# A graph-attention kernel: each group's last message tile made on ScalarE, and the transposes moved behind the sixth tile's addition

### What does this kernel compute?

```python
h = jax.nn.leaky_relu(feat @ W.T + b, negative_slope=NEG_SLOPE)
h = h.reshape(N, NUM_HEADS, OUT_DIM)
e_src = jnp.sum(h * w_att_src, axis=-1)
e_dst = jnp.sum(h * w_att_dst, axis=-1)
e = jax.nn.leaky_relu(e_src[src] + e_dst[dst], negative_slope=NEG_SLOPE)
m = jax.ops.segment_max(e, dst, num_segments=N)
ex = jnp.exp(e - m[dst])
s = jax.ops.segment_sum(ex, dst, num_segments=N)
a = ex / s[dst] * dist
msg = h[src] * a[:, :, None]
out = jax.ops.segment_sum(msg, dst, num_segments=N)
...
x = x + _L0_gnn_ref(_layernorm(x, axis=-1), edge_attr_8, src, dst, ...)
x = x + _L0_ffn_ref(_layernorm(x, axis=-1)[None], ...)[0]
```

### What does the change do?

The last of the seven message tiles is left out of the vector engine's list. The vector engine makes that tile's eight coefficients a second time, in SBUF, and ScalarE makes the tile by eight products of 64 values, each with one head's coefficient as its scale. In ScalarE's list they stand behind the exponentials and ahead of the copy of the sums of group u - 2. TensorE's transposes for group u + 4 go from ahead of group u's additions to behind its sixth addition.

```diff
+        last_coef = sb("w_last_coef", [P, 2, HEADS])
...
# vector engine, messages(g)
+                    if g >= 2:
+                        dve.wait_ge(d["last_msg"], HEADS * (g - 1))
+                    nc.vector.tensor_tensor(by_half(last_coef[:, g % 2, :]), row_heads(gathered[:, s, GROUP - 1, :]),
+                                            by_half(keep["dist"][:, (g + 1) * GROUP - 1, :]), ALU.mult
+                                            ).then_inc(d["last_coef"], 1)
                     dve.wait_ge(d["coef"], g + 1)
-                    for j in range(GROUP):
+                    for j in range(GROUP - 1):
...
# tensor engine, add_up(g)
-                        pe.wait_ge(d["msg"], g * GROUP + j + 1)
+                        if j < GROUP - 1:
+                            pe.wait_ge(d["msg"], g * (GROUP - 1) + j + 1)
+                        else:
+                            pe.wait_ge(d["last_msg"], HEADS * (g + 1))
                         add_tile(g, j, j == 0, j == GROUP - 1).then_inc(d["sums"], 1)
...
+                        if j == 5:
+                            stage(g + 4, transpose)
...
                     if u < 0:
                         stage(u + 2, at_edges)
-                    stage(u + 4, transpose)
+                        stage(u + 4, transpose)
                     stage(u, add_up)
...
# scalar engine
+                def last_messages(g):
+                    j = GROUP - 1
+                    act.wait_ge(d["last_coef"], g + 1)
+                    for h in range(HEADS):
+                        values = row_values(gathered[:, g % S, j, :])[:, h // (HEADS // 2), h % (HEADS // 2), :]
+                        nc.scalar.activation(values, values, ACT.Copy, scale=last_coef[:, g % 2, h:h + 1]
+                                             ).then_inc(d["last_msg"], 1)
...
                 for u in rounds(5, 2):
                     stage(u, exps)
+                    stage(u, last_messages)
                     stage(u - 2, evacuate)
                     stage(u + 3, turn_member)
                     front(u)
                     unit_steps(u)
```

More of the change, by code:

```diff
@@ L849, in attend_windows @@
         s_win = [sem(f"w_window_loaded{i}") for i in range(M)]
-        names = ("member member_t memberT edge_dst at_dst raised shift score leaky diff ex coef msg sums evac").split()
+        names = ("member member_t memberT edge_dst at_dst raised shift score leaky diff ex coef last_coef msg last_msg sums evac").split()
         d = {k: sem("w_" + k) for k in names}
```

### Where does the old version spend its time?

The page is one execution under the profiler, slowest core; times in us unless marked ns, Lnnn a source line. Parts: engine busy times, 40 slices in busy tenths (PEclk is TensorE's granted clock), DMA queues, the critical chain, the costliest instruction groups (busy, mean ns, idle before and its releaser), DMA issues. The chain is left out here.

```text
span 1386.1 us, 20443 instructions
## 1 busy us (share of the span) xinstructions
PE 1181.8 (85%) x5787; PEld 792.9 (57%) x5787; DVE 1076.4 (78%) x2703; ACT 464.3 (33%) x1020; POOL 915.2 (66%) x968
## 2 busy tenths in 40 slices
PE   7999953988888888887899799899899898984995
PEld 3444423876676666666766576665666556771332
DVE  3798884977777777778976997888896969973851
ACT  5676731211111111111332232332324231314872
POOL 2766776777777777777777777777777656714410
PEclk9999975999999999999999999999999999996987
DMA  6886746888888888889888888898988787835522
GB/s 222 283 266 217 231 155 188 246 245 244 240 244 248 237 245 243 242 230 307 245 244 291 233 282 285 238 322 239 295 264 290 220 270 202 269 103 192 192 86 75
DMA packets 148839, 324.65 MB, mean 234 GB/s; under 512 B 44574, under 2 KB 44958, under 8 KB 148719
## 3 DMA queue, kind: packets, MB, share of 16 engines
q0 software_dynamic: 63136, 209.02, 51.6%
q1 hardware_dynamic: 85583, 114.26, 24.6%
HBM read 268.35 MB, written 54.61 MB: 233 GB/s over the span
## 5 line engine op out<-in xcount | busy, mean ns | idle before, releaser
L183 POOL DMA_INDIRECT gathered<-table_h,k_src x784 | 747.8, 954 | 264.6 <-issue 171.7
L1148 PE MATMUL bank<-gathered,member 128*121 128x260 f32 x3136 | 778.4, 398 | 19.4 <-DVE gathered L1039 19.2
L1148 PEld LDWEIGHTS bank<-gathered,member 128*121 128x121 f32 x3136 | 569.5, 189 | 153.8 <-issue 51.1
L1039 DVE TENSOR_TENSOR gathered<-gathered,bank 128x512 f32<-128x512 f32 x784 | 478.7, 681 | 3.8
L1235 ACT ACTIVATE gathered<-w_diff 128x56 f32<-128x56 f32 x112 | 27.7, 247 | 528.9 <-DVE w_diff L1026 514.0
L536 PE MATMUL bank<-k_x_ahead,xT 128*128 128x512 f32 x392 | 171.6, 599 | 5.7 <-DMA xT<-in_xT 4.8
L342 POOL TENSOR_TENSOR k_agg_ahead<-hrow,w_both 128x512 f32<-128x512 f32 x98 | 123.5, 1283 | 73.2 <-DVE edst L378 51.2
L1132 PE MATMUL bank<-w_ident,member 128*121 128x128 bf16 x784 | 70.6, 232 | 116.1 <-DVE member L995 101.6
L1132 PEld LDWEIGHTS bank<-w_ident,member 128*121 128x121 bf16 x784 | 58.5, 142 | 153.7 <-DVE member L995 108.0
L536 PEld LDWEIGHTS bank<-k_x_ahead,xT 128*128 128x128 f32 x392 | 74.5, 192 | 102.8 <-issue 92.6
L995 DVE TENSOR_TENSOR member<-bank,k_rel 128x847 f32<-128x847 f32 x112 | 115.4, 1032 | 0.0
(11 more groups left out here) (209 smaller groups left out, 991.9 us busy)
## 6 DMA issues: line engine op xcount, KB each, us to landing
table_agg<-summed SPq DMA_DIRECT2D x111, 243.8 KB
table_h<-hrow SPq DMA_DIRECT2D x49, 260.0 KB, 2.3
xt<-in_x SPq DMA_DIRECT2D x49, 256.0 KB, 4.0
xT<-in_xT SPq DMA_DIRECT2D x49, 256.0 KB, 4.2
gathered<-table_h,k_src POOLq DMA_INDIRECT x784
k_x_ahead<-in_x SPq DMA_DIRECT2D x11, 1024.0 KB, 10.8
k_agg_ahead<-table_agg SPq DMA_DIRECT2D x9, 1040.0 KB, 10.0
out<-gathered SPq DMA_DIRECT2D x7, 1024.0 KB, 4.2
```

The source lines that it names most:

```text
L183: pool.indirect_dma_start(out=keep["gathered"][:, g % SLOTS, j, :], out_offset=None, in_=t["h"][:, :], in_offset=bass.IndirectOffsetOnAxis ...
L1039: nc.vector.tensor_tensor(values, values, by_half(coef[:, j * HEADS:(j + 1) * HEADS]).unsqueeze(3) .to_broadcast([P, 2, HEADS // 2, HD]), ...
L1148: last = nc.tensor.matmul(sums_of(g)[:, a, :], member[:, g % M, j, :], gathered[:, g % S, j, a * HALF:(a + 1) * HALF], start=start, stop=stop)
```

### What were the times without the change?

| | before |
|---|---|
| median of three executions | 1388.02 us |
| the profiled execution, its own time | 1388.11 us |
| its span in the trace | 1386.1 us |
| TensorE products, busy | 1181.8 us (85%) |
| VectorE, busy | 1076.4 us (78%) |
| ScalarE, busy | 464.3 us (33%) |
| GpSimd, busy | 915.2 us (66%) |
| issuing a gather on GpSimd (L183), 784 of them | 747.8 us, 954 ns each |
| a message tile on VectorE (L1039), 784 of them | 478.7 us, 681 ns each |
| mean granted TensorE clock | 0.944 |

### Did it help?

The edit cost 2.4% of the run time.

The changed kernel takes 1420.62 us, the median of eight executions (1415.84 to 1424.0), where the kernel before took 1388.21 us in executions taken beside it (1383.15 to 1388.82): a ratio of 1.0241, with a 95% interval of 1.0223 to 1.0258. It is slower by 32 us.

A forecast was written before the change was run, and what follows sets the result against it. GpSimd's issue of gathers was taken to set the pace until about 1050 us; after that 12 rounds at 1.5 us cost 18 us, less 4 us saved: 14 us more, 1402 us, range 1385 to 1421 us.

The forecast's parts named there:

- The direction: Whole kernel: slower; chance of slower by over 0.5% 0.68, within 0.5% 0.22, faster by over 0.5% 0.1.
- the ring: Late rounds with unit steps: exponentials, coefficients, TensorE's additions, unit steps, ScalarE's copies, next exponentials; 11.6 us before the change.
- the late copy of the sums: ScalarE's list: the copy waits behind second coefficients and products, so TensorE's additions begin 1.5 us later.
- The added time of one round: Each round in the ring with unit steps: 1.5 us longer, as additions begin near 736.0 instead of 734.48.
- the second coefficients: VectorE, after the first coefficients end at 732.87: making them again adds 0.2 us to the chain before the products.
- the forecast's 736.0: Timeline time near which TensorE's additions would begin after the change, in the round whose exponentials start at 732.36.
- The number of rounds that count: Late rounds, from about 1050 us on: 12 of some 20 pay 1.5 us each, 18 us.
- VectorE's saving: Late rounds VectorE bounds: one tile less (681 ns), a small product more (0.22 us); 0.4 us in about ten, 4 us.
- The transposes' move: TensorE, rounds in the ring: transposes are out of the additions' way, yet additions begin 1.5 us later.

### Why the prediction missed the size

The main cause of the measured 32 us is the place of the eight products in ScalarE's list. They stand ahead of the copy of the sums of group u - 2, which TensorE waits for before it begins group u. The cost falls in the 35 of 112 rounds in which TensorE also runs unit steps, the products of the small network, for five chunks of nodes. With that copy put ahead of the products, and nothing else changed, the kernel took 1377.36 us instead of 1420.62; put ahead in only the 35 rounds with unit steps, 1380.13 us; put ahead in only the other 77, 1414.12 us.

**The direction and the ring: right.** The forecast named the late copy of the sums, and the ring from exponentials over additions and unit steps to the next exponentials. The trace shows that ring at 12.71 us instead of 11.61, with TensorE idle for 1.43 us of it.

**The added time of one round: too large.** The forecast took 1.5 us. Measured are 1.1 us in a round with two steps of the network's second layer (11.61 to 12.71) and in one with two of its first (8.34 to 9.45), and 0.9 us as the mean of all 35 rounds with unit steps. The products took 2.02 us, inside the forecast's 2.0 to 2.5, but the steps of the chain overlap: the second coefficients were done 0.06 us after the first, not 0.2, and the copy of the sums began 0.1 us before the products' end. The first addition came 3.20 us after the exponentials' start; the forecast's 736.0 stood for 3.6.

**The number of rounds that count: the step that failed.** The forecast said that the gathers' issue sets the pace until about 1050 us, so that only 12 late rounds pay, 18 us in all. The even rate of GpSimd, 40 issues in 50 us up to there, was taken as proof. But it shows only that the five groups' room was not yet full. What tells who sets the pace is whether anyone waits for the gathered rows, and the waits of VectorE in the kernel before say no from 690 us on (first 300 to 690 us, then 690 to 1200; total us, times, longest):

```profile
DVE w_score L1016 <- DMA gathered<-table_h,k_src: 75.6, 38, 5.9
```

```profile
DVE bank L1032 <- ACT gathered L1235: 42.3, 20, 4.2
DVE at_dst L1002 <- PE bank L1141: 9.8, 11, 1.8
DVE w_score L1016 <- DMA gathered<-table_h,k_src: 7.2, 5, 2.4
```

From the first chunk's unit steps on, what VectorE waited for was mostly the exponentials, that is the ring, and GpSimd just ran ahead into free room. So each lengthened round pushed the end back, though gathers went on at full rate for another 350 us in the kernel before and 250 us in the changed one. The 35 rounds with unit steps got 31.2 us longer, against the 18 us forecast: 11.4 us in the 14 rounds of the last two chunks, and 19.8 us in the 21 rounds of the first three, of which the forecast counted next to nothing.

**VectorE's saving: the size near, by luck.** The forecast gave 4 us, 0.4 us in each of ten rounds from about 1050 us on. Measured are 4.2 us, but in other rounds: in the 11 between the chunks' steps, all ahead of that time, where the forecast held that nothing saved counts. VectorE sets the pace there, busy for 96.5 of their 100.4 us in the kernel before. The last twelve rounds, which have no unit steps, lost 3.0 us where a saving was to be expected: with the copy of the sums put ahead of the products in all rounds but those with unit steps, this stretch took 92.0 us instead of 97.6, where it was 94.7 before the change.

In sum: 1.4 (the rounds up to 54) + 31.2 - 4.2 + 3.0 = 31.4 us, against a forecast of 18 - 4 = 14.

**The transposes' move: it hid part of the damage.** The forecast said that they would be out of the additions' way, and so it was. With the products but the transposes in their old place the kernel took 1568.38 us; with the transposes moved and no products, 1383.84, a ratio of 0.9985 (0.9967 to 1.0004) to the kernel before. Alone it moves the time by nothing that can be told; beside the late products it spares the copy of the membership and the transposes themselves from standing in the same ring.

### What carries over to other kernels?

Work moved to an idle engine is paid for by what stands behind it in that engine's list. Here, with the transposes moved as well, 2 us of products ahead of a 0.6 us copy that frees PSUM cost 2.4%, and behind it they gave 0.7%.

A producer that runs at an even rate into a ring of buffers is not thereby the one that sets the pace. Look for waits on its data, stretch by stretch: where there were next to none here, the consumers set the pace already, and what was added to their chain of waits counted from there and not from where the ring was full.

### What did the runs show of the hardware?

Eight ScalarE products of 128 x 64 values, each with a per-partition scale, have a mean of 334 ns but take 2.02 us together, 252 ns apiece: neighbours overlap. The Trainium skill's page "ScalarE: Activation LUTs", section "What ACT_TABLE_LOAD costs", gives for an ACTIVATE with one pointer operand 280 ns + 0.833 ns for each element, and an overlap of 93 ns between neighbours. By that the estimate is 333 ns for one and 8 x 333 - 7 x 93 = 2.01 us for eight, and the trace agrees with both. The mean of one, summed, would overstate them by a third.

With the transposes left in their old place, behind the late products, TensorE idled 1.9 us once in each round. Its granted clock then fell in part of the rounds: the mean was 0.89 from 300 to 750 us, where it was 0.97 in the kernel before and in the changed one, and twelve products took 4.5 us where they otherwise took 2.8. Why it fell behind some of these idle times and not behind others stays open. In the changed kernel the mean over the span is 0.949 against 0.944 before: no part of its 32 us shows as the clock's.
